# A five-layer graph network on one core: source matmuls in finer runs, ScalarE normalising after the neighbour stage, and the last edge layer woven with the projection of the table

**Trace summary.** The page is one execution under the profiler, slowest core; times in us unless marked ns, Lnnn a source line. Parts: engine busy times, 40 slices in busy tenths (PEclk is TensorE's granted clock), DMA queues, the critical chain, the costliest instruction groups (busy, mean ns, idle before and its releaser), DMA issues.

```text
span 2855.5 us, 71252 instructions
## 1 busy us (share of the span) xinstructions
PE 2452.2 (86%) x29217; PEld 1898.5 (66%) x29217; DVE 1602.9 (56%) x2949; ACT 689.4 (24%) x1589; POOL 734.1 (26%) x761
## 2 busy tenths in 40 slices
PE   4488898869777787999999999979999999987673
PEld 3488454447766777955454545469999999986663
DVE  8888546976888897930010001267666666642224
ACT  2355571015767772011111111020000000000000
POOL 3000000000000000000000000057777777777772
PEclk9555899976888888999999999989999999985655
DMA  5100003560000000200000000022222222222221
GB/s 154 39 0 0 15 8 106 182 96 3 4 4 4 4 3 23 63 12 1 1 1 0 1 1 1 1 64 59 61 60 60 60 60 60 61 59 56 57 56 42
DMA packets 100076, 109.91 MB, mean 38 GB/s; under 512 B 38621, under 2 KB 72578, under 8 KB 99620
## 3 DMA queue, kind: packets, MB, share of 16 engines
q1 hardware_dynamic: 74857, 54.03, 7.2%
q0 software_dynamic: 25024, 52.94, 7.1%
HBM read 101.23 MB, written 8.14 MB: 38 GB/s over the span
## 4 chain that ended last, share of the span: by engine, by line
PE 49%; POOL 19%; DVE 13%; issue 12%; DMA 1%; DVEq 1%; SPq 1%; ACT 1%; POOLq 0%; ACTq 0%
PE quick_ps L1436 23%; POOL quick_big L525 19%; PE quick_ps L1590 4%; PE quick_ps L1505 3%; DVE quick_hot_high L882 3%; PE quick_ps L1495 3%; PE quick_ps L1387 3%; PE quick_ps L1527 3%; PE quick_ps L1622 3%; PE quick_ps L1394 2%; PE quick_ps L1668 1%; PE quick_ps L1657 1%; SPq L373 1%; DVE quick_hot_high L726 1%; DMA quick_big<-quick_low 1%
## 5 line engine op out<-in xcount | busy, mean ns | idle before, releaser
L525 POOL DMA_INDIRECT quick_big<-quick_table,quick_idx x732 | 707.2, 966 | 2027.7 <-DMA quick_table<-quick_T 1803.1
L1436 PE MATMUL quick_ps<-quick_A,quick_T 128*128 128x512 fp8e4 (+1 forms) x2625 | 536.8, 362 | 15.3 <-DVE quick_T L754 15.3
L1436 PEld LDWEIGHTS quick_ps<-quick_A,quick_T 128*128 128x128 bf16 x2625 | 227.3, 101 | 266.8 <-issue 34.9
L1622 PE MATMUL quick_ps<-quick_T,quick_A 128*128 128x128 bf16 x5700 | 356.4, 219 | 7.6 <-DVEq L998 7.6
L1657 PE MATMUL quick_ps<-quick_big 128*128 128x128 f32 x1616 | 272.4, 320 | 93.5 <-DVE quick_big L1019 83.3
L1622 PEld LDWEIGHTS quick_ps<-quick_T,quick_A 128*128 128x128 bf16 x5700 | 338.8, 98 | 10.4 <-DVEq L998 7.8
L1657 PEld LDWEIGHTS quick_ps<-quick_big 128*128 128x128 f32 x1616 | 233.8, 223 | 118.2 <-DVE quick_big L1019 101.3
L975 DVE TENSOR_TENSOR quick_A<-quick_ps,quick_node_id 128x640 bf16<-128x640 f32 x385 | 288.7, 817 | 33.9 <-PE quick_ps L1616 30.3
L1495 PE MATMUL quick_ps<-quick_hot_high,quick_hot_low 64*128 64x25 bf16 x9600 | 155.3, 173 | 100.2 <-DVE quick_hot_high L882 84.3
L1019 DVE TENSOR_TENSOR quick_big<-quick_big,quick_ps 128x512 f32<-128x512 f32 x202 | 138.7, 687 | 182.4 <-PE quick_ps L1657 163.8
L1668 PE MATMUL quick_ps<-quick_big 128*128 128x76 f32 x1616 | 238.9, 311 | 0.0
(11 more groups left out here) (207 smaller groups left out, 2553.1 us busy)
## 6 DMA issues: line engine op xcount, KB each, us to landing
quick_big<-quick_low SPq DMA_DIRECT2D x101, 256.0 KB, 3.8
quick_big<-in_edge_attr_dram SPq DMA_DIRECT2D x200, 64.0 KB
quick_big<-quick_table,quick_idx POOLq DMA_INDIRECT x732
quick_wlist<-quick_big SPq DMA_DIRECT2D x1, 2080.0 KB, 7.4
quick_T<-quick_wlist SPq DMA_DIRECT2D x1, 2080.0 KB, 12.6
quick_table<-quick_T SPq DMA_DIRECT2D x6, 256.0 KB, 2.3
out_dram<-quick_X SPq DMA_DIRECT2D x1, 1536.0 KB
quick_dis_e<-in_c_base_dram SPq DMA_DIRECT2D x1, 404.0 KB
```

Source lines behind the costliest of these rows:

```text
L525: pool.indirect_dma_start(out=out_of(r, t), out_offset=None, in_=table[:, :], in_offset=bass.IndirectOffsetOnAxis(ap=idx[:, r, t:t + 1], a ...
L1436: ins = mm(p_bank(k)[:, 0:wide_n], parts[:, j, part, :], A8[:, j, c * P:c * P + wide_n], start=(j == 0 and part == 0), stop=(j == NT - 1 a ...
L1622: ins = mm(ps[:, 6, 0:P], hot_src[:, r, j, :], T3[:, j, k, :], start=(j == 0 and k == 0), stop=(j == NT - 1 and k == 2))
```

**Old kernel.**

| what | value |
|---|---|
| time, median of three runs | 2847.46 us (2843.01 to 2848.67) |
| time of the profiled execution | 2857.4 us |
| its span | 2855.5 us |
| TensorE busy | 2452.2 us, 86% |
| VectorE busy | 1602.9 us, 56% |
| GpSimd busy | 734.1 us, 26% |
| ScalarE busy | 689.4 us, 24% |
| chain that ended last | PE 49%, POOL 19%, DVE 13%, issue 12% |

**Reference program.**

```python
x = _layernorm(x + L0(x, src, dst))                       # two GCN layers
x = _layernorm(x + L1(x, src, dst, edge_weight))          # weighted mean of neighbours
x = _layernorm(x + L2(x, src, dst, edge_attr_16))         # five edge layers
x = _layernorm(x + L3(x, src, dst, edge_attr_16))

# L1
neigh_sum = segment_sum(feat[src] * edge_weight[:, None], dst)
rst = feat @ W_self.T + b_self + (neigh_sum / max(deg, 1)) @ W_neigh.T

# L2, each of five layers
msg = dis[src] * dis[dst] * ((h @ W)[src] + edge_attr @ edge_w.T + edge_b)
h = segment_sum(msg, dst) + b                             # relu but in the last layer

# L3
xw = x @ W
out = segment_sum(xw[src] * (edge_attr @ edge_w), dst) + b
```

**Modification.** Four edits are made, in three places. In the pair stage, the source matmuls of the pair before stand behind each batch of eight columns (half a group) in runs of about two tiles, and not behind each group. After the neighbour stage VectorE makes only the scales and offsets, ScalarE normalises and scales the tiles, and TensorE and VectorE go on to the edge attributes without waiting for it. In the last edge layer each chunk is normalised by itself (with a root of its own), and its turn and product for the table stand two chunks behind its spread (`LAG`); the bf16 parts of the table are begun after all chunks, and the load of `src_two` stands ahead of the last table store. The rows from one-hot matmuls in the last layer are as they were.

```diff
 CH = 4
 CHUNKS = [(c, min(CH, NT - c)) for c in range(0, NT, CH)]
+LAG = 2
 
...
         out += [(st, c, w, who) for c, w in CHUNKS]
     out += [("neigh", 2 * q, min(2, NT - 2 * q), "dve") for q in range(PAIRS)]
-    for l in range(5):
-        out += [(f"edge{l}", c, w, "act" if l < 4 else "dve") for c, w in CHUNKS]
-    out += [("last", c, w, "act") for c, w in CHUNKS]
+    for l in range(4):
+        out += [(f"edge{l}", c, w, "act") for c, w in CHUNKS]
+    for m, (c, w) in enumerate(CHUNKS):
+        out.append(("edge4", c, w, "dve"))
+        if m >= LAG:
+            out.append(("last", *CHUNKS[m - LAG], "act"))
+    out += [("last", c, w, "act") for c, w in CHUNKS[-LAG:]]
     return out
...
             place.append(item_count.get(it[0], 0))
             item_count[it[0]] = place[-1] + 1
-        slot = [(k - first_item["edge0"] if it[0].startswith("edge") else place[k]) % 2 for k, it in enumerate(items)]
+        slot = [(k - first_item["edge0"] if k >= first_item["edge0"] else place[k]) % 2 for k, it in enumerate(items)]
+        last_layer = list(range(first_item["edge4"], NI))
+        number = {it[:2]: k for k, it in enumerate(items)}
+        final = [number["edge4", c] for c, _ in CHUNKS]
+        table_items = [number["last", c] for c, _ in CHUNKS]
 
...
                 sp.dma_start(EWB[t * EK:(t + 1) * EK, t, :], a["L3_gnn_edge_w"]).then_inc(ewb_zero, 16)
 
-            sp.wait_ge(p_ready, first_item["last"])
-            sp.dma_start(src_two, two_d[:, 0:(HYB + 2) * P]).then_inc(two_in, 16)
-            for k in range(first_item["last"], NI):
+            for m, k in enumerate(table_items):
+                if m == len(table_items) - 1:
+                    sp.wait_ge(p_ready, final[-1] + 1)
+                    sp.dma_start(src_two, two_d[:, 0:(HYB + 2) * P]).then_inc(two_in, 16)
                 c, w = items[k][1:3]
...
             roots = [3]
 
-            def norm(out_t):
+            def deviations():
                 v.wait_ge(dve_done, n[0])
                 link(ts(root[:, 0, 0:NT], mv[:, :, 1], EPS, None, ALU.add))
                 v.sem_inc(root_asked, 1)
                 roots[0] += 1
                 v.wait_ge(root_done, roots[0])
                 link(v.reciprocal(sd[:, 0, :], root[:, 1, 0:NT]))
+
+            def norm(out_t):
+                deviations()
                 for j in range(NT):
...
             for q in (PAIRS - 2, PAIRS - 1):
                 take("neigh", INV, first_item["neigh"] + q)
-            norm(X)
-            link(tt(T[:, :, :], X[:, :, :], wide(deg[:, DIS2, :], P), ALU.mult))
-            v.sem_inc(x_ready, 1)
-
+            deviations()
+            link(v.scalar_tensor_tensor(out=sd[:, 1, :], in0=mv[:, :, 0], scalar=-1.0, in1=sd[:, 0, :],
+                                        op0=ALU.mult, op1=ALU.mult))
+            v.sem_inc(scales_ready, 1)
 
...
                         chunk_last(l, m - 1)
                 chunk_last(l, len(CHUNKS) - 1)
-            take("edge4", DIS2)
-            norm(X)
-            v.sem_inc(x_ready, 1)
+            for m, (c, w) in enumerate(CHUNKS):
+                take("edge4", DIS2, final[m])
+                v.wait_ge(dve_done, n[0])
+                link(ts(root[:, 0, 0:w], mv[:, c:c + w, 1], EPS, None, ALU.add))
+                v.sem_inc(root_asked, 1)
+                roots[0] += 1
+                v.wait_ge(root_done, roots[0])
+                link(v.reciprocal(sd[:, 0, c:c + w], root[:, 1, 0:w]))
+                for j in range(c, c + w):
+                    ins = ts(X[:, j, :], X[:, j, :], mv[:, j, 0:1], sd[:, 0, j:j + 1], ALU.subtract, ALU.mult)
+                link(ins)
+                v.sem_inc(x_ready, 1)
 
...
             sums_out(PAIRS - 1, 0, NT - 2 * (PAIRS - 1))
             root_of()
+            act.wait_ge(scales_ready, 1)
+            for j in range(NT):
+                act.activation(X[:, j, :], X[:, j, :], ACT.Identity, scale=sd[:, 0, j:j + 1],
+                               bias=sd[:, 1, j:j + 1]).then_inc(x_scaled, 1)
+                if j:
+                    act.wait_ge(x_scaled, j)
+                    act.activation(T[:, j - 1, :], X[:, j - 1, :], ACT.Copy, scale=deg[:, DIS2, j - 1:j])
+            act.wait_ge(x_scaled, NT)
+            act.activation(T[:, NT - 1, :], X[:, NT - 1, :], ACT.Copy, scale=deg[:, DIS2, NT - 1:NT]).then_inc(x_ready, 1)
             def chunk_first(l, m):
...
                 chunk_mid(l + 1, n_c - 2)
                 chunk_mid(l + 1, n_c - 1)
-            stage("edge4")
-
-            root_of()
+            asked = 0
+            for k in last_layer:
+                if items[k][0] == "last" and place[k] == asked:
+                    root_of()
+                    asked += 1
+                move(k)
+                if k > last_layer[0] and items[k - 1][0] == "last":
+                    take(k - 1)
+                if items[k][0] == "edge4" and place[k] == asked + 1:
+                    root_of()
+                    asked += 1
+            take(NI - 1)
 
             def table_first(m):
                 c, w = CHUNKS[m]
-                act.wait_ge(*z_taken(first_item["last"] + m))
+                act.wait_ge(*z_taken(table_items[m]))
                 act.copy(T3[:, c:c + w, 0, :], T[:, c:c + w, :]).then_inc(hi_ready, 1)
 
             def table_mid(m):
@@ -1284,16 +1324,8 @@
                 act.wait_ge(r_ready, chunk_base(5) + m + 1)
                 act.copy(T3[:, c:c + w, 1, :], T[:, c:c + w, :]).then_inc(mid_ready, 1)
 
-            k0 = first_item["last"]
             for m in range(n_c):
-                move(k0 + m)
-                if m:
-                    take(k0 + m - 1)
-                if m > 1:
-                    table_first(m - 2)
-            take(k0 + n_c - 1)
-            table_first(n_c - 2)
-            table_first(n_c - 1)
+                table_first(m)
             for m in range(n_c):
...
                                          start=(n_p == 0), stop=(n_p == len(parts) - 1))
                     ins.then_inc(hot_used, 1)
+                    if between:
+                        between(b)
 
...
             def pair_groups(q, par, follow, n_g=P // CG):
 
-                done = 0
+                turns = 2 * n_g - 3
+
+                def sources(g, b):
+                    s = 2 * g + b - 1
+                    if not follow or not 0 <= s < turns:
+                        return
+                    if s == 0:
+                        neigh_start(q - 1, 1 - par)
+                    upto = -(-NT * (s + 1) // turns)
+                    ins = neigh(1 - par, 2, range(-(-NT * s // turns), upto))
+                    if upto == NT:
+                        ins.then_inc(p_ready, 1)
+
                 for g in range(n_g):
-                    group(g % 2, q * (P // CB) + (2 * g + 1), q * (P // CG) + (g + 1), (1, 2, 3))
-                    if follow and g < n_g - 1:
-                        if g == 0:
-                            neigh_start(q - 1, 1 - par)
-                        upto = -(-NT * (g + 1) // (n_g - 1))
-                        ins = neigh(1 - par, 2, range(done, upto))
-                        done = upto
-                        if upto == NT:
-                            ins.then_inc(p_ready, 1)
+                    group(g % 2, q * (P // CB) + (2 * g + 1), q * (P // CG) + (g + 1), (1, 2, 3), lambda b: sources(g, b))
                 if follow:
...
 
 
-            pe.wait_ge(x_ready, 3)
+            pe.wait_ge(*z_taken(k0 + item_count["neigh"] - 1))
...
             pe.wait_ge(aug_ready, 1)
             owed = None
-            for l in range(5):
+            for l in range(4):
                 k0 = first_item[f"edge{l}"]
                 for m in range(len(CHUNKS)):
                     spread(k0 + m, owed=owed if m == 0 else None)
                     if m:
                         product(k0 + m - 1)
                 owed = k0 + len(CHUNKS) - 1
-            product(owed)
-            pe.wait_ge(x_ready, 4)
-            stage("last", lambda k: turn(k, X))
+            for k in last_layer:
+                if items[k][0] == "edge4":
+                    spread(k, owed=owed if k == last_layer[0] else None)
+                else:
+                    pe.wait_ge(x_ready, 4 + place[k])
+                    turn(k, X)
+                if k > last_layer[0]:
+                    product(k - 1)
+            product(NI - 1)
             pe.wait_ge(flag_go, 1)
```

**Effect.** The kernel now needs 1.1% less time.

The changed kernel takes 2816.88 us (median of four runs, 2813.39 to 2822.14), the kernel before 2848.07 us in the same comparison. The ratio is 0.9893 with a 95% interval of 0.9871 to 0.9916: faster by 1.1%, about 31 us, where 47 us had been forecast.

The account below looks back on a forecast made before the run. The prediction took three places as limited by different things, in the pair stage VectorE waiting for TensorE's long source runs. Its terms 26 + 4 + 10 + 7 = 47 us gave 2800 us, range 2783 to 2822 us.

Parts of the forecast that it names:

- The finer source matmuls: Pair stage: runs of about four matmuls fit beside VectorE's next batch, removing most of its 45.1 us wait; 26 + 4 us.
- the turns of TensorE's loop: Pair stage: some of VectorE's wait for TensorE remains there, as the change does not touch that delay.
- The 4 us of the short pair: Short last pair of the pair stage, whose source runs are the longest: cutting them finer gains 4 us.
- the alternative that ScalarE's low one-hots hold the pairs: Pair stage: ScalarE's low one-hots, not TensorE, hold the pairs, so the stage gains nothing; slower overall given 0.03.
- ScalarE's normalising: Behind the pair stage: ScalarE takes over normalising (6.50 us) and scaling (3.49 us), attribute units start at once; 10 us.
- The woven last layer: Last layer: normalising and waits between stages go, about 14 us, less about 7 us of woven work and waits; 7 us.
- The outcome that was feared: Pair stage gains nothing, woven layer stalls TensorE some 4 us per chunk: 28 lost, 17 gained, about 2858 us; slower 0.03.

**Why the prediction was right in direction and range, and too large.**

The kernel became faster by about 31 us (2848.07 to 2816.88 us, ratio 0.9893, 0.9871 to 0.9916). The forecast was 2800 us in a range of 2783 to 2822 us, so direction and range held, the range with 5 us to spare; the sum of 47 us was half as large again as the gain. The excess lies in one term, the largest, which came to half of its forecast or less.

**The finer source matmuls: the step that failed.** The forecast gave them 30 us, 26 in the eleven full pairs of tiles and 4 in the short last pair, because runs of about four matmuls behind each batch would fit beside VectorE's next batch of one-hots. The run was mis-sized: two source tiles for a pair are four f32 matmuls, each with two records in the trace, and take 1.16 us at the full clock. With its batch TensorE needs 1.80 us from start to start, and VectorE 1.84 us: no slack. At the head of all eleven pairs, where TensorE had waited for VectorE just before (1.36 and 1.01 us in one of them), the clock was at half rate, the run took 2.08 us and run and batch 2.77 us, so VectorE waited. Its wait for TensorE fell from 45.1 us to 31.2 us, where the forecast left some 19 us. About 9 us of it stand at the turns of TensorE's loop, which the forecast rightly left as they were; the other 22 us stand at the head of the pairs. The eleven full pairs took 372.7 us in the changed kernel and 374.6 us with this edit alone, against 384.1 to 387.8 us without it: 10 to 15 us. The edit alone made the kernel 8 us faster (ratio 0.9971, 0.9955 to 0.9987). The 4 us of the short pair did not come: its runs of five tiles take 2.50 us, more than VectorE's batch, and it took 19.8 us against 18.7 to 19.5 us without the edit. TensorE bounds it however its work is cut: it was busy for 18.2 of 18.5 us there before, and for 19.4 of 19.7 us after.

Two runs show that cause. With only one source tile computed in each run, and the others left out, VectorE waited 8.2 us and the full pairs took 353.2 us, although ScalarE built the same one-hots: the alternative that ScalarE's low one-hots hold the pairs is out. With four matmuls of no use added behind each of the batches that have no source run, the clock in the pairs rose from 0.82 to 0.95, the first run of a pair took 1.16 us instead of 2.08 us in seven of the eleven pairs, and the full pairs took 357.9 us; the kernel was some 10 us faster than the changed one (2800.58 us, ratio 0.9859 against 0.9893) with more work in it. So of the 15 to 22 us that this term fell short, at least some 10 were lost to the clock. The Trainium skill (TensorE: Matmul & The Clock Gate, section "What's actually happening") says that the throttled rate is the default and that activity releases it. The trace agrees: 2.08 us for the run behind idling, 1.16 us for the same run behind added work in those seven pairs.

**ScalarE's normalising: right, 10 us forecast.** TensorE and VectorE no longer wait for the 6.50 us of normalising and the 3.49 us of scaling; the first attribute matmul follows the last taking of a product after 5.43 us instead of 15.04 us. With this edit alone the kernel was 13 us faster (9 to 17), with 9.4 us in the trace. The attribute stage behind it kept its 114 us. ScalarE needs longer for the tiles than VectorE did (0.48 us and 0.39 us a tile, partly overlapped), and it costs nothing, since nobody waits for it there. The Trainium skill (ScalarE: Activation LUTs, section "What ACT_TABLE_LOAD costs") says that each pointer operand of one value a partition adds about 93 ns to an activation; the trace agrees, 0.48 us with scale and bias as pointers against 0.39 us with the scale alone.

**The woven last layer: right in the net, 7 us forecast from 14 less 7.** The end of the layer lost 16.4 us (45.0 to 28.6 us from the last spread matmul to the first table matmul), and inside the layer 6 us came back, 10.7 us with this edit alone. Of these, the moved turns and products were counted; that TensorE may fall to half its clock behind the first woven turn, as it did with this edit alone, was not. Alone the edit made the kernel 5 us faster (2 to 8.5). One term was left out: the load of `src_two` moved behind all but the last of the table's stores, and TensorE now waits 2.68 us for it, on the chain that ended last. From the first table matmul on the last layer took as long as before (925 us to the sums), so the lead was kept to the end.

The three parts alone give 8 + 13 + 5 = 26 us, together they gave 31 us with an interval of 24 to 37 us, so they add up within what can be told. The outcome that was feared, the pair stage gaining nothing and the woven layer losing 28 us, did not come: the pairs gained 10 to 15 us, and the layer gave back 6 to 11 us.

**What to carry to other kernels.**

Before counting a wait as won, add up what the engine that is waited for has to do in one round of the other engine, at the clock that it has there: 0.71 us of batch and 1.09 us of run, from start to start, against 1.84 us leave no slack, and at half the clock they leave a debt. Cutting work finer moves where it stands, not how much it is, and idle time left in between can cost the clock; a few useless matmuls in such a gap were worth about 10 us here. A load that is needed early would belong ahead of stores that wait for late data in the same queue; no run here tried that order.

**What the runs showed of the hardware that was not expected.**

The same matmuls in finer runs ran at a lower clock. The windows row of the eleven full pairs before (us, busy us of PE, PEld, DVE, ACT and POOL with counts, granted clock, DMA share, GB/s):

```profile
693.00:1081.00 388.00, 303.94 (x9604) 275.79 (x9603) 340.56 (x588) 279.21 (x716) 0.00 (x0) 0.87 0.02 4
```

There 9604 matmuls kept TensorE busy for 303.9 us at a clock of 0.87; in the changed kernel the same 9604 took 319.2 us at 0.82, and with the added ones (9839 in all) 334.9 us at 0.95. The two kernels that held only one of the other edits had 0.87 there as well, and the one with the finer runs alone 0.82. With about half the source tiles the clock was 0.59, mostly its lower level. Just when it rose in a pair differed from one pair to the next; why the finer runs hold less of the full clock than the longer ones was not tried further.
